# Values of a cross-attention item projected once for all heads and scattered by 25 transfers; instruction order laid anew with one filler

## The diff under test

The keys of an item are loaded once (77 columns instead of 231), one product gives the values of all 77 keys and 128 columns, VectorE copies them to `v_tok` (a part of `hidden`), and SyncE copies them from there into `v_flat` piece by piece: 25 pieces of up to 77 partitions x 8 floats. The product with the table waits for these transfers. `WARM` goes from 130 fillers to 1, and the order of every engine and the turns of the PSUM banks are new.

```diff
+VALUE_RUNS = [(h, c, max(h * SK, c * P), min((h + 1) * SK, (c + 1) * P)) for h in range(H) for c in GROUP_CHUNKS[h // HP] if h * SK < (c + 1) * P and (h + 1) * SK > c * P]
...
-WARM = [Warm(CROSS[0], 0, 40), Warm(CROSS[-1], 1, 90)]
+WARM = [Warm(CROSS[0], 0, 1)]
...
     "sync":
-        "Z4 L2 U4 L1 U8 L1 U16 L1 U4 L1 Z3 W1 Z1",
+        "Z4 L1 V1 L1 V1 U2 V1 U2 L1 V1 U4 L1 U20 L1 U4 L1 Z3 W1 Z1",
...
     "tensor":
-        "X1 V1 Z1 X1 K2 X1 Z1 X4 K19 V3 X2 K3 V4 X3 V9 K2 V1 X1 V1 X1 V1 X4 V5 X2 V1 K2 V3 X3 P1 V4 P3 V5 P1 X1 U1 V1 X1 "
...
-        "X1 V1 Z1 X3 Z4 K1 F1 K8 F6 K6 F1 V2 Z3 V1 Z1 V5 Z1 V1 X1 V1 X4 V1 K2 V1 K14 V3 X2 V4 X2 V1 K18 V4 Z1 V1 Z2 V1 Z2 "
-        "K32 V3 Z2 V2 Z1 V1 Z1 V1 Z1 V1 W3 Z3 W3 Z3",
+        "X2 Z1 V1 Z1 X5 V2 X1 V1 X3 V8 X1 V6 X2 V1 X1 V1 X1 V1 X1 V1 X1 V3 X2 V3 X2 V1 P1 V3 P1 V1 X1 V1 P1 V2 P1 V2 P1 "
...
+        "X1 V3 Z1 X1 V1 Z2 X1 V1 Z1 X1 Z1 F1 V1 F7 V2 Z2 V1 Z1 V1 Z1 V4 Z1 V1 X1 V1 X2 V1 X1 V1 X2 V3 X2 K1 V3 X1 Z1 V1 "
+        "Z4 V10 Z2 V1 Z2 V2 Z1 V2 W3 Z3 W2 Z2 W1 Z1",
...
     "vector":
-        "X2 V1 Z4 X4 Z1 X5 V1 X1 V1 X2 V1 X1 V1 X1 Z1 X3 P1 X2 P1 V1 P2 X1 P2 V1 P1 X1 P1 X3 P2 T2 X1 V2 Z1 P3 T2 X1 P1 "
+        "Z1 X1 V1 Z1 X2 Z1 X3 Z1 X6 V1 Z1 V1 X2 V2 X2 Z1 X3 P1 X2 P3 X1 V1 P2 V1 P1 X2 V1 P1 X2 V1 T1 P1 T1 P1 X1 Z1 U1 "
...
+        v_tok = hidden[0:SK, 0, 0:D]
...
+            def value_units(it):
+                n = it.index % 2
+                sp.wait_ge(*ps.drained(it, "VF"))
+                sp.wait_ge(ones_in, 16)
+                if it.index > 1:
+                    sp.wait_ge(*ps.full(before2(it), "O", TILES - 1))
+                for head, c, first, end in VALUE_RUNS:
+                    at = head % HP * OW
+                    sp.dma_start(v_flat[first - c * P:end - c * P, n, PAIRS.index((head // HP, c)), at:at + HD],
+                                 v_tok[first - head * SK:end - head * SK, head * HD:(head + 1) * HD]).then_inc(values_in[n].sem, 16)
+                yield
...
-                    for c, (first, end) in enumerate(CHUNK_GROUPS):
-                        start, pairs = c * P % SK, CHUNK_PAIRS[c]
-                        last = mm(to[:, pairs[0] * HP * HD:pairs[1] * HP * HD], keys_in[:, s, start:start + P],
-                                  wv[:, first * HP * HD:end * HP * HD], start=True, stop=True)
+                    last = mm(to[0:SK, 0:D], keys_in[:, s, 0:SK], wv, start=True, stop=True)
...
-                        pe.wait_ge(*ps.drained(it, "VF"))
+                        pe.wait_ge(*values_in[s](it))
...
-                    v.tensor_tensor(values, of, own_key.rearrange("p (n h) -> p n h", h=HP).unsqueeze(3).to_broadcast([P, len(PAIRS), HP, HD]),
-                                    ALU.mult).then_inc(ps.empty(it, "VF"), 1)
+                    if it.index:
+                        dve.wait_ge(*values_in[before(it).index % 2](before(it)))
+                    v.tensor_copy(v_tok, ps.bank(it, "VF")[0:SK, 0:D]).then_inc(ps.empty(it, "VF"), 1)
```

More of the change, by code:

```diff
@@ L144 @@
     "sync":
-        "Z4 L2 U4 L1 U8 L1 U16 L1 U4 L1 Z3 W1 Z1",
+        "Z4 L1 V1 L1 V1 U2 V1 U2 L1 V1 U4 L1 U20 L1 U4 L1 Z3 W1 Z1",
     "gpsimd":
[4 rows of a table removed]
[4 rows of a table added]
     "tensor":
[11 rows of a table removed]
-    "scalar":
[10 rows of a table removed]
-    "vector":
[8 rows of a table removed]
[13 rows of a table added]
+    "scalar":
[11 rows of a table added]
+    "vector":
[10 rows of a table added]
 }
 BANK_TURNS = (
[L187 to L194, removed]
+    "012345670132567401325674301205120675413205641732056741320756320412075463512643507261503264507132045712361054702361573015"
+    "407312567431025602457321746014567152173613765025431764532765432763051463103406274531704576312064320576152617615260452316"
+    "074231650471650721340513403742513062570462012503125074650716520374165265046150415347201563401720341720354712603547124724"
+    "160354671261024637524170521740562403157624031764176415041274365170451236701436203560273502157340257402576017061706132057"
+    "364105763241762305740621053275362453614532604521063421507634507632154630157214635725725174632507416325146073251467460713"
+    "602410752413672504167253041657162305714605714236023567140235671405617253406572134506721354072615347206153472061352470652"
+    "2413241740740765321407653214076532147065312"
 )
@@ L214, in bank_order @@
             yield from ((int(bank), *group) for bank, *group in next(streams[turn[0]]))
-WIDTHS = {"k_set": (D, 1, GH), "q_set": (D, 1), "v_set": (D, len(PAIRS) * HP), "o_set": (D, 1, D),
+WIDTHS = {"k_set": (D, 1, GH), "q_set": (D, 1), "v_set": (D,), "o_set": (D, 1, D),
           "layer_set": (CH * D, 2 * HC * P, HC * D, 2 * HC, 2, D), "rot_set": (4 * TILES * LD, LAYERS * 4 * LD),
@@ L327, in build @@
         wq, bq_col = cut(q_set, WIDTHS["q_set"])
-        wv, own_key = cut(v_set, WIDTHS["v_set"])
+        wv = v_set
         wo, bv_col, bo_row = cut(o_set, WIDTHS["o_set"])
@@ L412, in build @@
         qk_scale = qk_scale.rearrange("p (l k s d) -> p l k s d", l=LAYERS, k=2, s=2)
-        keys_in = int_d.rearrange("p t f -> p (t f)").bitcast(F32)[:, 0:2 * 3 * SK].rearrange("p (n k) -> p n k", n=2)
+        keys_in = int_d.rearrange("p t f -> p (t f)").bitcast(F32)[:, 0:2 * SK].rearrange("p (n k) -> p n k", n=2)
         wq_raw = rot_a[:, 0:2, 0:F]
@@ L441, in build @@
         biased_ready = counter("biased_ready", second_x, tiles)
+        values_in = [Counter(sem(f"values_in{n}"), [((it,), 16 * len(VALUE_RUNS)) for it in CROSS if it.stage == "A" and it.index % 2 == n]) for n in range(2)]
         exp_ready = counter("exp_ready", CROSS, tiles)
@@ L544, in _ @@
             sp.dma_start(score_bias, io["score_bias"]).then_inc(bias_in, 16)
-            play(ORDER["sync"], {**{k: chain(feed_units, feeds) for k, feeds in FEED_STREAMS.items()}, "U": chain(output_units, attn), "L": chain(load_units, CROSS[2:])})
+            play(ORDER["sync"], {**{k: chain(feed_units, feeds) for k, feeds in FEED_STREAMS.items()}, "U": chain(output_units, attn), "L": chain(load_units, CROSS[2:]), "V": chain(value_units, [it for it in CROSS if it.stage == "A"])})
             sp.wait_ge(stored, 16 * sum(len(feeds) for feeds in second.values()))
@@ L1277, in value_units @@
                 if it.stage == "A":
[L1278 to L1281, removed]
                     dve.wait_ge(*ps.full(it, "VF"))
-                    of = ps.bank(it, "VF")[:, 0:len(PAIRS) * HP * HD].rearrange("p (n h d) -> p n h d", h=HP, d=HD)
-                    values = v_flat[:, it.index % 2, :, 0:HP * OW].rearrange("p n (h w) -> p n h w", w=OW)[:, :, :, 0:HD]
-                    v.tensor_tensor(values, of, own_key.rearrange("p (n h) -> p n h", h=HP).unsqueeze(3).to_broadcast([P, len(PAIRS), HP, HD]),
-                                    ALU.mult).then_inc(ps.empty(it, "VF"), 1)
+                    if it.index:
+                        dve.wait_ge(*values_in[before(it).index % 2](before(it)))
+                    v.tensor_copy(v_tok, ps.bank(it, "VF")[0:SK, 0:D]).then_inc(ps.empty(it, "VF"), 1)
                     yield
@@ L1319, in feed_units @@
                     return
+                if feed is second["Z"][0]:
+                    dve.wait_ge(*values_in[1](CROSS[B - 1]))
                 step(normalise("Z", root_ready[stream](feed, 0), h_z, xb, some))
@@ L1475, in constants @@
     rot = rot.reshape(4, TILES, P, LD).transpose(2, 0, 1, 3)
-    return {"c_ident": eye, "c_shift": shift, "head": head, "own": own, "ones": ones, "rot": rot.astype(np.float32).reshape(P, -1), "mask": mask.reshape(P, -1)}
+    return {"c_ident": eye, "c_shift": shift, "head": head, "ones": ones, "rot": rot.astype(np.float32).reshape(P, -1), "mask": mask.reshape(P, -1)}
 def layout(inputs, bf16):
@@ L1514, in layout @@
     arrays = {
-        "x": inputs["x"], "keys": np.concatenate([ctxT] * 3, 2), "key_tables": key_tables, "value_tables": value_tables,
+        "x": inputs["x"], "keys": ctxT, "key_tables": key_tables, "value_tables": value_tables,
         "k_set": side(inputs["L0_xattn_Wk"], inputs["L0_xattn_bk"], c["head"]), "q_set": side(inputs["L0_xattn_Wq"], inputs["L0_xattn_bq"]),
-        "v_set": side(inputs["L0_xattn_Wv"], c["own"]), "value_ones": c["ones"], "o_set": side(inputs["L0_xattn_Wo"], inputs["L0_xattn_bv"], rows(inputs["L0_xattn_bo"])),
+        "v_set": inputs["L0_xattn_Wv"], "value_ones": c["ones"], "o_set": side(inputs["L0_xattn_Wo"], inputs["L0_xattn_bv"], rows(inputs["L0_xattn_bo"])),
         "wqkv": np.stack(wqkv), "layer_set": np.stack(layer_sets), "rot_set": side(c["rot"], *scales),
```

## What the kernel has to compute

```python
qh = _split_heads(q @ Wq + bq)
kh = _split_heads(k @ Wk + bk)          # k = v = ctx, (4, 77, 128)
vh = _split_heads(v @ Wv + bv)
scores = jnp.einsum('bhqd,bhkd->bhqk', qh, kh) / np.sqrt(HD)
attn = jax.nn.softmax(scores, axis=-1)
out = jnp.einsum('bhqk,bhkd->bhqd', attn, vh)
out = out.transpose(0, 2, 1, 3).reshape(q.shape[0], q.shape[1], -1)
return out @ Wo + bo
```

## The kernel as it stood

| what | value |
|---|---|
| median of 3 runs | 598.77 us (598.45 to 598.8) |
| profiled execution, its own time | 596.89 us |
| its span | 595.0 us |
| PE busy, instructions | 539.0 us (91%), 5896 |
| PEld / DVE / ACT / POOL busy | 391.4 / 439.4 / 447.1 / 391.2 us |
| chain that ended last | PE 51%, ACT 21%, DVE 16%, issue 7%, POOL 5%, DMA 1% |
| load of `score_bias` (2464 KB), issue to landing | 17.1 us |

### One profiled run, no edit

The page is one execution under the profiler, slowest core; times in us unless marked ns, Lnnn a source line. Parts: engine busy times, 40 slices in busy tenths (PEclk is TensorE's granted clock), DMA queues, the critical chain, the costliest instruction groups (busy, mean ns, idle before and its releaser), DMA issues.

```text
span 595.0 us, 15523 instructions
## 1 busy us (share of the span) xinstructions
PE 539.0 (91%) x5896; PEld 391.4 (66%) x5896; DVE 439.4 (74%) x1070; ACT 447.1 (75%) x1176; POOL 391.2 (66%) x239
## 2 busy tenths in 40 slices
PE   6888999999899999999999999998979998989822
PEld 5667666686578766776765757667665786767702
DVE  3949999868857568575546678636897589979786
ACT  3276779867997898698698788789778985955714
POOL 2010689897959899999786899893849444433221
PEclk9999999999999999999999999999998999999875
DMA  9900000102000300200200200200000300000000
GB/s 312 378 2 11 19 19 22 39 3 53 10 2 3 74 19 3 63 1 2 64 1 14 51 1 3 58 17 20 3 2 1 93 21 2 1 19 2 1 18 19
DMA packets 12955, 21.50 MB, mean 36 GB/s; under 512 B 1489, under 2 KB 7505, under 8 KB 12753
## 3 DMA queue, kind: packets, MB, share of 16 engines
q1 hardware_dynamic: 12448, 20.25, 11.4%
q10 hardware_dynamic: 432, 0.25, 0.2%
HBM read 12.11 MB, written 1.05 MB: 22 GB/s over the span
## 4 chain that ended last, share of the span: by engine, by line
PE 51%; ACT 21%; DVE 16%; issue 7%; POOL 5%; DMA 1%; DVEq 0%; ACTq 0%; POOLq 0%
PE ps L841 5%; ACT probs_l L1087 5%; PE ps L910 4%; PE ps L754 4%; PE ps L769 4%; PE ps L899 3%; PE ps L935 3%; PE ps L888 3%; PE ps L869 3%; PE ps L881 2%; PE ps L702 2%; PE ps L942 2%; PE ps L854 2%; DVE neg_max L1246 2%; ACT probsT L1020 2%
## 5 line engine op out<-in xcount | busy, mean ns | idle before, releaser
L624 POOL TENSOR_TENSOR inv_norm<-guarded,minus_half 128x16 f32<-128x16 f32 x32 | 93.3, 2914 | 26.0 <-DVE guarded L1398 25.9
L1087 ACT ACTIVATE probs_l<-ps,neg_max_l 128x128 f32<-128x128 f32 x256 | 90.5, 392 | 10.1 <-DVE neg_max_l L1405 9.8
L640 POOL TENSOR_TENSOR probs_l<-probs_l,row_sum_l 128x1024 f32<-128x1024 f32 x32 | 60.6, 1897 | 23.0 <-DVE row_sum_l L1413 23.0
L628 POOL TENSOR_TENSOR rot_a<-rot_a,rot_b 128x1024 f32<-128x1024 f32 x32 | 75.6, 2363 | 0.0
L1389 DVE TENSOR_TENSOR rot_a<-ps,rot 128x512 f32<-128x512 f32 x64 | 43.8, 685 | 38.8 <-ACT squares L1070 35.0
L841 PE MATMUL ps<-w_qkv,hT_l 128*128 128x512 f32 x128 | 63.2, 605 | 1.1 <-DVE probs L1250 0.6
L633 POOL TENSOR_TENSOR rot_a<-rot_a,inv_norm 128x1024 f32<-128x1024 f32 x32 | 61.0, 1905 | 2.9
L1087 ACT ACTIVATION_READ_ACCUMULATOR probs_l<-ps,neg_max_l 128x1 f32 x256 | 59.5, 232 | 0.0
L1020 ACT ACTIVATE probsT<-ps 128x512 f32<-128x512 f32 (+1 forms) x96 | 44.7, 534 | 13.2 <-PE ps L754 12.8
L1001 ACT ACTIVATE probs<-probs 128x1232 f32<-128x1232 f32 x32 | 39.6, 1239 | 19.2 <-DVE probs L1255 11.7
L1405 DVE TENSOR_REDUCE neg_max_l<-ps 128x4 f32<-128x512 f32 x64 | 41.4, 683 | 12.6 <-PE ps L869 12.3
(11 more groups left out here) (162 smaller groups left out, 1350.5 us busy)
## 6 DMA issues: line engine op xcount, KB each, us to landing
v_win<-v_win SPq DMA_DIRECT2D x56, 128.0 KB, 2.3
bias_t<-score_bias SPq DMA_DIRECT2D x1, 2464.0 KB, 17.1
layer_w<-layer SPq DMA_DIRECT2D x2, 900.0 KB, 10.4
w_qkv<-wqkv SPq DMA_DIRECT2D x2, 768.0 KB, 9.7
v_flat<-value_tables SPq DMA_DIRECT2D x4, 272.0 KB, 2.7
x_res<-x SPq DMA_DIRECT2D x4, 256.0 KB, 6.8
probs_l<-rot SPq DMA_DIRECT2D x1, 768.0 KB, 6.9
out<-x_res SPq DMA_DIRECT2D x3, 256.0 KB, 2.2
```

What stands on the lines that cost most here:

```text
L624: g.tensor_tensor(inv_norm[:, t], guarded[:, t], minus_half, ALU.pow).then_inc(norms_inverted.sem, 1)
L628: g.tensor_tensor(rot_a[:, t], rot_a[:, t], rot_b[:, t % 2], ALU.add).then_inc(rot_added.sem, 1)
L640: g.tensor_tensor(w, w, row_sum_l[:, t].unsqueeze(2).to_broadcast([P, LH, P]), ALU.mult).then_inc(probs_ready.sem, 1)
L1087: last = a(probs_l[:, t % 2, tile(hd)], ps.bank(it, "S", t, half)[:, tile(c)], ACT.Exp, bias=neg_max_l[:, t, hd:hd + 1], accum_out=row_sum ...
```

## A guess before measuring

It took TensorE to bound the middle and waits on VectorE, ScalarE and GpSimd to set both ends; -7 + 3 - 2 + 8 + 2 = +4 us gave 603 us, 8 times in 10 between 588 and 615, slower 0.55.

## On the chip

The kernel now needs 4.3% more time.

The kernel got slower: 623.64 us (622.89 to 626.66) against 598.61 us, a ratio of 1.0429 with a 95% interval of 1.0394 to 1.0463.

What follows compares the result with a forecast made beforehand.

Steps and rivals of the forecast that it cites:

- minus 7 us for the short projection: Value projection, 20 short TensorE instructions an item on the chain: 9 us saved over four items, 7 counted as two could hide theirs.
- plus 3 us for the transfers: First product with the values, at 27.74 us before, cannot start before about 32 us: 4 us later, 3 counted.
- plus 8 us for the lost fillers: 129 of 130 fillers go, 258 matmuls: minus 2 us in the middle, plus 8 behind it, plus 2 at the start.
- 11 to 13 us of issuing: SyncE's 25 transfers for one item, at 0.45 to 0.66 us for an ordinary issue; the first item's follow the loads.
- a delay of 4 us: First item's product with the values moves from 27.74 us to about 32 us; 3 us of it counted.
- minus 2 us in the busy middle: Time won back from dropped fillers where TensorE is busy; little, since they sit mostly in waits.
- plus 8 us near the end: Without fillers the clock falls some 30 us earlier; about 10 us of real matmuls on the chain take twice as long.
- plus 2 us at the start: Loss at the kernel's start from the missing fillers, counted beside the plus 8 us behind the middle.
- VectorE's weight sum: At the start VectorE begins with the weight sum, said to point the same way as the later first product; no own size.

## Looking back

### Why the prediction was right in direction by luck and wrong in size

The main cause: copying the values to the table takes 25 issues of 0.78 us one after the other, 19.4 us an item, between a projection and the product that needs it. TensorE waited 36.8 us for them in three items. With the transfers left out the kernel took 582.81 us instead of 623.64 us, with every second one left out 599.98 us, and with the old way of making the values put back in the new order 593.65 us.

The prediction said 603 us, as the sum of minus 7 us for the short projection, plus 3 us for the transfers and, in all, plus 8 us for the lost fillers. "Slower" came out of the fillers alone: projection and transfers together were minus 4 us. The runs show the opposite. The transfers cost 40.8 us, and the new order with one filler cost nothing. So the direction was right by luck.

**The step that failed: the price of the transfers, 3 us.** The prediction took 11 to 13 us of issuing for an item, charged the first item alone with a delay of 4 us, and counted 3. Two things were wrong.

The larger one: the later items were not priced at all, although the trace of before showed that the second had no lead. Its projection ran from 46.77 to 48.91 us, and its first product began at 51.57 us:

```profile
51.57 1.25 PE ps L769 x34
```

Whatever takes 20 us in between must show. It did: the waits were 4.2, 17.7 and 15.0 us, so 32.7 of the 36.8 us lie in the second and third item. Only the fourth item, whose issues ended at 192.5 us and whose product came at 194.21 us, shows no wait. The charge on the first item was about right, helped by VectorE's later start (below): with the transfers left out its first product began at 34.83 us, with them at 40.16 us, 5.3 us later.

The smaller one: a piece takes 0.78 us, not the 0.45 to 0.66 us of the loads read before, so an item is 19.4 us. Even the price that the prediction took would have shown: with 13 pieces an item, 10.2 us of issuing, the kernel was still 17.2 us longer than without any (599.98 and 582.81 us).

The Trainium skill, "DMA: Bandwidth & Descriptors", section "Rules for kernel authors", says to merge many small transfers into a large one, and to issue early and wait late so that the fixed cost overlaps. The runs agree with both as far as they go: with 13 pieces instead of 25 the kernel took 599.98 us instead of 623.64 us, and the fourth item, whose projection stood 22.3 us ahead of its use, hid the transfers. One merged transfer was not tried.

**The projection, minus 7 us: the mechanism was right, a little small.** The prediction worked out 9 us and counted 7, since two of the items could hide theirs. The new order took 593.65 us with the ten products and 582.81 us with the single one and no transfers, so 10.8 us; nothing of it was hidden.

**The fillers, in all plus 8 us: about right for the old order, not for the new one.** The prediction took minus 2 us in the busy middle, plus 8 us near the end, where the clock would fall some 30 us earlier, and plus 2 us at the start. The kernel before with all fillers taken out and nothing else changed took 605.53 us, a ratio of 1.0148. Its part behind the last projection of the windowed blocks was 7.4 us longer at a lower granted clock, as forecast; the start was 1.2 us shorter and the middle 3.0 us longer, both against their sign.

In the new order, with one filler and the old way of making the values, the clock fell as well: it was 0.89 at 525 to 540 us and 0.77 at 540 to 555 us, against 1.00 in both before. But that kernel is no slower than before (ratio 0.9949). It loses 14.7 us ahead of the first projection of the windowed blocks and gains 11.9 us between the first and the last and 6.7 us behind. The prediction charged the fillers' loss and gave the new order nothing. What in the order makes up for it was not taken apart.

**VectorE's weight sum, named but hardly priced.** VectorE now begins with the sum over the second feed-forward's weights and waits for their load until 10.89 us, so the first statistics of the tokens run at 12.08 us instead of 4.06 us. Without any transfers the first product with the table still began at 34.83 us instead of 27.74 us. That the weight sum is the cause is read from the traces, not tested alone. These 7 us hide some of the first item's issuing, whose wait was 4.2 us, and 13.6 us with the transfers in the old order. With the old way of making the values in the new order the first product began at 39.47 us, after with transfers at 40.16 us.

The sum of 603 us came out 20 us short. The transfers stood in it as 3 us and cost 40.8 us; against that the projection gave 10.8 us instead of 7, and order and fillers together gave 3.3 us (593.65 us beside 596.92 us for the kernel before in the same round) instead of costing 8.

### What to carry to other kernels

A copy cut into many small pieces is priced by its number of issues on one queue, not by its bytes: pieces times the time of an issue, plus one landing. Set that against the lead, the time between the producer and the first use in the order as it stands, for every item and not for the first alone. Here 25 times 0.78 us and one landing of 2 to 3 us make 22 us from projection to product, and the leads without the transfers were 16.8, 4.5, 8.0 and 22.3 us: the waits were 4.2, 17.7, 15.0 and none. Saving 2 us of matmuls by a hand-over of 20 us pays only where the producer can be moved 20 us ahead.

### What the hardware showed that was not expected

An issue of a piece of at most 2.4 KB takes longer on SyncE (a median of 0.74 us, 0.78 us from one to the next) than most loads of 64 to 900 KB in the same trace (0.43 to 0.6 us; four took 0.68 to 2.67 us), while the 16 DMA engines were 3.9% busy. The size of the piece hardly matters: one partition of 32 bytes took 0.65 us, 77 partitions took 0.77 to 0.81 us. Why these issues are dearer than the loads was not tested. The Trainium skill, "DMA: Bandwidth & Descriptors", section "Issuing engines are not separate DMA queues", calls the time to initiate a transfer usually small beside the transfer itself. For one piece the trace agrees, 0.74 us beside some 3 us from issue to landing. For 25 in a row it does not: the landings overlap and the issues do not, so 19.4 us of issuing stand beside one landing.

The long waits of the second and third item also cost clock. TensorE's granted clock was 0.58 on average from 64 to 82 us, of which it was busy 1.07 us, so for most of that time it stood at the lower of its two levels. The product behind the wait took 2.31 us, against 1.25 us at the full clock in the kernel without the transfers. The Trainium skill, "TensorE: Matmul & The Clock Gate", Part 1, says that an idle array goes to half rate, and the trace agrees.
